# One hidden-layer operation from GpSimd to ScalarE, one early table load removed, and more filler matmuls in the top-k loop

**Profile.** One profiled execution on the slowest core, in us unless ns is written; L12 is line 12 of the kernel. 1 busy time (PEld: TensorE's weight loads), 2 busy tenths in 40 slices (PEclk: granted clock), 3 DMA queues, 4 the chain that ended last, 5 costly groups with the idle time before them and its releaser, 6 DMA issues.

```text
span 892.7 us, 18849 instructions
## 1 busy us (share of the span) xinstructions
PE 793.7 (89%) x5796; PEld 623.2 (70%) x5802; DVE 655.2 (73%) x2739; ACT 491.1 (55%) x1280; POOL 542.3 (61%) x729
## 2 busy tenths in 40 slices
PE   7999998998788666867877979999999999998897
PEld 5677776886566444645655869788878879887775
DVE  4888776889979999999999863465555542526887
ACT  5777764568886897979887231222212112226673
POOL 3565643687863978888776126455555655237883
PEclk9999999999999697989999999999999999999999
DMA  8200001000000082000123622222222243140011
GB/s 284 75 1 2 1 2 48 1 1 1 1 2 1 1 336 89 1 26 7 66 72 119 196 72 43 31 43 43 36 43 42 37 99 46 19 108 1 13 36 48
DMA packets 37822, 46.70 MB, mean 52 GB/s; under 512 B 4326, under 2 KB 33870, under 8 KB 37723
## 3 DMA queue, kind: packets, MB, share of 16 engines
q1 hardware_dynamic: 29243, 35.77, 11.9%
q0 software_dynamic: 8480, 9.72, 7.1%
HBM read 33.80 MB, written 11.68 MB: 51 GB/s over the span
## 4 chain that ended last, share of the span: by engine, by line
PE 58%; DVE 23%; POOL 6%; issue 5%; ACT 5%; DMA 1%; another core or an unknown queue 1%; DVEq 0%; SPq 0%; POOLq 0%; ACTq 0%
PE ps L3018 10%; PE ps L3029 10%; DVE experts L1818 4%; PE ps L2460 3%; DVE experts L1804 3%; PE ps L2487 3%; PE ps L2364 3%; PE ps L3073 2%; PE ps L3047 2%; DVE m L1797 2%; DVE m8b L1811 2%; PE ps L2445 2%; PE ps L2472 2%; PE ps L2806 2%; PE ps L2786 1%
## 5 line engine op out<-in xcount | busy, mean ns | idle before, releaser
L2086 DVE COPY ptall<-experts 128x512 f32 x136 | 53.7, 437 | 98.0 <-PE ps L3018 51.9
L1394 ACT ACTIVATE wk<-ps 128x1024 f32<-128x1024 f32 x34 | 34.8, 1025 | 146.4 <-PE ps L3018 81.2
L3018 PE MATMUL ps<-xnT,ptall 128*128 128x128 f32 x896 | 105.0, 275 | 2.3 <-DVE ptall L2086 1.8
L3018 PEld LDWEIGHTS ps<-xnT,ptall 128*128 128x128 f32 x896 | 102.4, 192 | 3.1 <-issue 2.2
L3029 PE MATMUL ps<-experts,wk 128*128 x448 | 102.0, 381 | 1.4 <-ACT xkeep L1404 1.4
L3029 PEld LDWEIGHTS ps<-experts,wk 128*128 128x128 f32 x448 | 82.9, 190 | 17.0 <-issue 6.8
L855 POOL DMA_INDIRECT xn<-expert_in,rown x34 | 36.7, 1081 | 80.3 <-PE ps L3004 53.2
L879 POOL DMA_INDIRECT token_sum<-xkeep,dest x28 | 48.5, 1733 | 31.5 <-ACT xkeep L1404 24.5
L646 POOL TENSOR_TENSOR experts<-experts,rden 128x616 f32<-128x616 f32 x32 | 38.9, 1217 | 46.8 <-DVE rden L1578 46.8
L1236 ACT ACTIVATE experts<-experts 128x77 f32<-128x77 f32 x248 | 62.2, 259 | 0.0
L762 POOL TENSOR_TENSOR experts<-experts,mx 128x616 f32<-128x616 f32 x31 | 38.0, 1226 | 33.3 <-DVE experts L1818 33.1
(11 more groups left out here) (385 smaller groups left out, 2360.3 us busy)
## 6 DMA issues: line engine op xcount, KB each, us to landing
experts<-in_ew SPq DMA_DIRECT2D x16, 1024.0 KB, 7.8
xkeep<-in_bw SPq DMA_DIRECT2D x2, 1024.0 KB, 7.8
expert_in<-xkeep SPq DMA_DIRECT2D x8, 256.0 KB, 3.4
x<-token_sum SPq DMA_DIRECT2D x8, 256.0 KB, 3.9
out<-x SPq DMA_DIRECT2D x7, 256.0 KB, 2.4
x<-in_x SPq DMA_DIRECT2D x1, 1536.0 KB, 9.6
token_sum<-x SPq DMA_DIRECT2D x4, 256.0 KB, 2.6
token_sum<-x SPq DMA_DIRECT2D x1, 1024.0 KB, 4.5
```

The source lines that it names most:

```text
L2086: ins = nc.vector.tensor_copy(tilew[:, v, c, :], experts[:, bass.ds(e * EW + (c * FF + v * 512), 512)])
L3018: ins = nc.tensor.matmul(ps[j % 2][:, v, k * P:(k + 1) * P], tilew[:, v, c, k * P:(k + 1) * P], xTb[j % 3][:, c, :], start=c == 0, stop=c ...
```

**Starting point.**

| what | value |
|---|---|
| median of 3 runs | 894.72 us |
| the profiled execution's own time | 894.63 us |
| its span | 892.7 us |
| busy share of the span: PE, DVE, POOL, ACT | 89%, 73%, 61%, 55% |
| 219 to 227 us (hidden layer, batch 0 and 1), busy: PE, DVE, ACT, POOL | 5.57, 7.52, 7.96, 6.02 of 8 us |
| 227 to 235 us, busy: PE, DVE, ACT, POOL | 5.50, 7.88, 6.49, 7.12 of 8 us |
| 251 to 259 us, busy: PE, DVE, ACT, POOL | 6.76, 6.23, 7.05, 5.31 of 8 us |
| 457 to 463 us (top-k loop), busy: PE, DVE, ACT, POOL | 4.84, 6.00, 5.41, 4.16 of 6 us |
| granted PE clock, 469 to 475, 475 to 481, 481 to 487 us | 1.00, 0.72, 1.00 |
| ACT_TABLE_LOAD at the removed line, 517.56 us | 1.28 us |
| chain that ended last, by engine | PE 58%, DVE 23%, POOL 6%, issue 5%, ACT 5% |

**Reference program.**

```python
# L1_ffn, "BitNet" layer: ternary weights, activations rounded to 8 bits per token
x_scale = clip(max(abs(x), axis=-1), EPS)
xq = clip(round(x * (127 / x_scale)), -128, 127) * (x_scale / 127)
h = gelu(xq @ W1q.T + b1)              # 256 -> 1024
x = x + tanh(g) * (quantised(h) @ W2q.T + b2)

# L2_xattn: 16 heads, only the 64 largest of 77 scores of a query enter the softmax
scores = keep_top_64(q @ k.T / 4);  probs = softmax(scores);  out = (probs @ v) @ wo.T + bo

# L2_ffn: 8 experts, each token goes to its best 2
h = gelu(expert_in @ w1);  y = h @ w2
```

**Modification.** Magic for half 1 of each batch moves from POOL to ACT, into ACT's next loop step; in the last but one step the query copies of the next layer stand ahead of it. A Gelu on an unused tile, ahead of the first expert tile, is removed; its table load goes with it. The filler matmuls ahead of the top-k transposes, until now at items 23, 28, 29 and 30, are also issued at items 24 to 27, whose steps hold an output tile.

```diff
@@ POOL, mid_hidden(b, t)
                 nc.gpsimd.tensor_tensor(fac, fac, mone[:, 0:1], ALU.pow).then_inc(ghs, 1)
-                if t:
-                    gp.wait_ge(ghs, TB * b + t + 1)
-                    gp.wait_ge(ghq, TB * b + t)
-                    if b:
-                        gp.wait_ge(ght, TB * b + t - 1)
-                    nc.gpsimd.tensor_scalar(hmag[t], hbuf[b % 2][t], fac, MAGIC, ALU.mult, ALU.add
-                                            ).then_inc(ghq, 1)
@@ ACT, loop over k of the hidden layer
                     if 0 <= k - 6 < B:
                         mid_norm_g(k - 6)
-                    if k == B + 10:
-                        top_queries(0, 1)
+                    if 0 <= k - 11 < B:
+                        if k == B + 10:
+                            top_queries(0, 1)
+                        mid_magic(k - 11, 1)
@@ ACT, ahead of the experts
-                nc.scalar.activation(ssum[1][:, :], gates[:, :], ACT.Gelu)
                 ac.wait_ge(routed.sem, routed.past(1))
@@ PE, top_probs(i)
-                    if N4 - 9 <= i < N4 - 1 and i + 2 not in top_parts:
+                    if N4 - 9 <= i < N4 - 1:
                         warm(14, 4)
```

**Predicted.** It took ACT to bound the hidden layer's batch 0, DVE batches 1 to 3 and the top-k steps. Terms 1.1 + 0.6 + 0 + 0.6 = +2.3 us gave 897.0 us, range 894.3 to 899.8 us.

**After the run.** Slower: a run takes 0.68% more time than it did.

The changed kernel took 900.89 us (median of 4 runs, 898.22 to 901.81) where the kernel before, beside it, took 894.91 us (894.63 to 895.68). The ratio is 1.0068, 95% interval 1.0044 to 1.0092: slower by some 6 us. The profiled execution took 897.16 us, less than any of the four, so its trace shows only part of the loss.

A forecast was written before the change was run, and what follows sets the result against it.

The forecast's parts named there:

- PE falls behind by up to 5 us: Top-k steps: 14 more matmuls, 1.64 us, in each of four steps make PE slower than DVE, late by up to 5 us.
- the lead that the scores have over DVE: Top-k loop: PE's lateness reaches the next scores, their lead over DVE takes most; +0.6 us in the last one or two items.
- The moved operation lies on the path for batch 0: Hidden layer, 221.94 to 228.54 us: ACT is busy 7.96 of 8 us, so the added operation goes into the chain, +1.1 us.
- the later 0.6 us: Hidden layer from batch 4 on: 1.14 us more fills ACT's short gaps, leaving perhaps 0.2 us per batch for three batches.
- The Gelu table load is hidden: First expert tile: the 1.28 us load moves to its Gelu, whose reader on PE starts at 536.27 us; cost 0.
- The way to the other side: 475 to 481 us: extra matmuls keep PE's clock up, transposes come earlier, ACT operation is absorbed; 893.5 us; chance of faster 0.07.
- The range, up to 899.8 us: Whole kernel: 894.3 to 899.8 us forecast around 897.0 us.

**Why the prediction was wrong: right places, too small a filler cost, and stretches at half clock.**

The change made the kernel slower by some 5 to 6 us (900.89 against 894.91 us), where +2.3 us was forecast. The cause is two losses of nearly equal size that add up: the filler matmuls of the third edit alone made the kernel 2.9 us slower (898.52 against 895.65 us, means), and the first two edits without the filler 2.8 us (898.40 us); the moved operation alone had 2.4 us (898.08 us).

- **PE falls behind by up to 5 us, and most of that fits into the lead that the scores have over DVE: +0.6 us.** This is the step that failed. PE did fall behind as forecast: with 14 filler matmuls a step takes it 7.0 us, where DVE's pitch is 6.4 us. The lateness did pass to ACT, whose queue holds the copy of PE's transposes ahead of the copy of the next scores. But the forecast put no number on the lead. Before the change ACT had the last item's scores ready only 3.3 us ahead of DVE's need. Counted from item 24, that copy came 4.9 us later with the change, and DVE, full until then, waited the difference, 1.61 us, in the execution of 897.16 us. The items from 24 to 31 took 48.0 to 48.6 us instead of 46.3. The forecast also had no term for the loop's tail, from there to PE's last product with the values: before, PE had idle time to give there, up to 2.66 us in a wait for POOL, and one of the last groups of 14 was on the chain; PE now arrives late and two are, +0.6 us. Together the filler cost 2.3 us in the one trace with PE at full clock there, and 2.9 us by the means.
- **The moved operation lies on the path for batch 0, +1.1 us, and adds 0.2 us for each of three later batches.** The place was right. With PE kept at full clock by filler in its waits, in both kernels, the move cost 1.2 us in the traces and 1.1 to 1.4 us in the times, and all of it is there by the Gelu of the next batch. From the fifth batch on a batch kept its 7.44 us, so the later 0.6 us were not there. Without that filler the move cost 2.4 us by its mean, and the forecast had no term for what is over. In the trace it is two stretches in which the granted clock fell from 1.00 (2.4 GHz) to half (1.2 GHz): PE was busy 0.66 of 3 us instead of 1.23 ahead of the first, behind it four matmuls that took 1.04 us took 1.67, and the stage took 65.2 us instead of 63.3, 0.4 us of it behind the first stretch and 1.5 behind the second. Whether the move brings such stretches is not shown. Kernels without it had them in the same two places: with the top-k filler alone the clock fell to 0.51 behind a wait of 1.78 us, as long as before the change, and with half that filler to 0.50 at 237 to 240 us, which cost 1.2 us. Filler in PE's waits brought the move's loss from 2.4 to 1.7 us (means 898.08 - 895.65 and 896.73 - 895.01 us, on two chips), which is within the scatter. The Trainium skill (TensorE: Matmul & The Clock Gate, HAM oscillation — how this bites in real kernels) tells of a matmul kernel whose waits for DMA throttle PE's clock, so that the work behind them starts slow. The traces agree in part: work behind a wait did start at half clock, but behind the same wait of 1.78 us the clock stayed at 1.00 in one execution and fell in another.
- **The Gelu table load is hidden: 0.** Right. It took 1.28 us ahead of the first expert Gelu, which ended 3 us before PE read its result; from the first expert tile to the end the kernel took 366.9 us before and after, and with or without the early load the median times differ by 0.1 us (897.69 and 897.81 us).
- **The way to the other side: more filler keeps PE's clock up at 475 to 481 us and the kernel gets faster.** The clock there was 1.00 in the 897.16 us execution, and nothing was won, as the transposes came later all the same. In the slower execution of 902.75 us it was at half from 474 to 478 us in spite of the filler, and again behind the loop, 0.56 at 489 to 492 us, where a filler group of 1.70 us took 2.85.
- **The range, up to 899.8 us.** It rested on one trace of the kernel before, in which no half-clock stretch lay in the hidden layer and none on the path in the tail. Those read there cost 0.2 to 1.7 us each, and in which execution they come is luck as far as these traces tell: the same kernel gave 897.16 and 902.75 us.

Half the filler cost 2.4 us by its mean, of which its trace places about 1.0 us in the last items and the tail. Whether less filler is cheaper in proportion stays open, as the times are too scattered for it. The share of the half-clock stretches in the 5 to 6 us stays open too: nine traces show them, too few to count how often each edit brings one.

**What to carry to other kernels.**

A lead belongs to the last engine that hands the data over: before adding work to PE, follow the result through every in-order queue to the full engine, and take the smallest slack on the way. Then compare it, in microseconds, with the lateness. Filler matmuls are free only inside a wait that PE really has; put into a step that is already nearly full they are ordinary work, and they also use up the idle time that later steps had. Where PE's clock may fall behind a wait, filler in just that wait, in both kernels, takes the clock out of the comparison and leaves the edit's own cost. A half-clock stretch in one trace does not show that the edit brought it: look first for one in traces of kernels without the edit.

**What was not expected of the hardware.**

In the same kernel the granted clock's half-speed stretches lie in other places from one execution to the next: the changed kernel had one in its hidden layer in the execution of 897.16 us, two in that of 902.75 us, with the same mean clock of 0.968 in both. The mean clock of an execution therefore says little about its time; what counts is whether PE is on the path in the stretch. And the scatter is wider than three runs show: the kernel before gave 894.63 to 895.11 us in the first three, and 893.83 to 898.02 us in 25.
